# A recommendation tower on one core: a zero-filled TensorE start, K loads tied to slots, and twelve pairs in six matmuls

## The chip, the cores and the metric

The kernel runs on one core of a Trainium2 chip. The metric is the device time of the whole program in microseconds (us), the median of three runs. TensorE (PE), VectorE (DVE), ScalarE (ACT) and GpSimd (POOL) compute; SyncE (SP) issues DMAs. TensorE's clock has two levels in this profile, 1.2 and 2.4 GHz, shown as a granted share of 0.5 and 1.0.

## What is computed

For 2048 samples, 32 embedding rows of 64 numbers are looked up. For each of the 496 pairs of fields a 64x64 matrix K is put between the two embeddings, which gives one number; 496 numbers and 16 dense inputs go through a three-layer perceptron. Everything is float32.

```python
e = jnp.stack([tbl_0[ids[:, 0]], ..., tbl_31[ids[:, 31]]], axis=1)
p = e[:, ROW_IDX]
q = e[:, COL_IDX]
z = jnp.einsum('bne,hne,bnh->bn', p, kernel, q)
h = jnp.concatenate([z, dense_ctx], axis=1)
h = jnp.maximum(h @ W_top1 + b_top1, 0.0)
h = jnp.maximum(h @ W_top2 + b_top2, 0.0)
y = h @ W_top3
```

## The kernel before

The batch is cut into 16 tiles of 128 samples. The fields form four groups of eight, and `plan` (line 55) writes the 496 pairs as 32 slots, in a fixed order that is the same for every tile. So there are 512 steps. A slot is of one of four kinds. "cross" and "turned" slots hold 16 pairs between a new pair of fields and an older group; "first" holds 16 pairs and "second" the last 12 pairs inside one group. K is 8 MB and stays in SBUF (`kst`) once it is loaded, one DMA for each slot, 256 KB or 192 KB.

**A step.** TensorE multiplies embeddings, turned by a transpose (`eT`), with the slot's part of K into one of three PSUM buffers (`T_RING`), lines 600 and 612, with halves x = 0 and x = 1 in the two halves of the rows and of the buffer. VectorE multiplies the result by the other embedding (lines 469 to 495). The sums over 64 are then taken by VectorE (line 508) and ScalarE (line 415), or for turned slots by TensorE in bursts (line 632). TensorE waits for the multiplication three steps back (`mult_done`) and VectorE for the products (`t_ready`). A logical float32 matmul is two MATMUL instructions in the trace, a transpose is one. A "second" slot has, in each half, runs of one, two, one and two fields j that share a field i, so 4 matmuls a half.

**Fields and transposes.** GpSimd gathers one field for 128 samples with one indirect DMA (line 350). In tile 0, two gathers complete a stack, TensorE transposes it (line 547) and ScalarE copies it out of PSUM (line 384). From slot 2 to slot 5 each step is preceded by one such transpose and copy. In later tiles eight fields are transposed at once, just ahead of use (`TR_STEP`, at steps -4, -1, 2 and 15 of the tile). A gather for tile 1, field f, waits until f multiplications of tile 0 are done.

**Start of the program.** SyncE's queue holds, in order: the indices of tile 0; the 32 K loads, each of which from slot 2 on may wait for a stack of gathers; after slot 6's load the indices of the other tiles; then two loads of dense inputs; then, when all gathers of tile 0 have landed, the weights of the perceptron (1.5 MB). On GpSimd's queue the identity matrix that the transposes need is finished (line 368) after the first eight gathers. The perceptron is first needed at step 41, the dense inputs at step 15, by the first sum burst.

Of the kernel before, what the change touches and what calls it, by code (L numbers as in the profile page):

```python
# [5 lines left out]
ALU = mybir.AluOpType  # L6
# [6 lines left out]
P = 128  # L13
BANK = 512
GF = 8
# [3 lines left out]
TURNED_RING = 8  # L19
# [19 lines left out]
         "cross0 cross1 turned2 cross0 turned1 turned2 cross0 cross1 turned2 cross0 turned1 turned2 first second")  # L39
PAUSE_AFTER = 4  # L40
EVAC_LEAD_0 = 3
EVAC_LEAD = 1
DVE_SHARE = {"cross": 6, "first": 8, "second": 8}
LAST_SHARE = {30: 9, 31: 11}
K_LEAD = 3
MIXED_CROSS = (0, 1, 3)
TR_STEP = (-4, -1, 2, 15)
# [7 lines left out]
def plan(fields):  # L55

    slots = []
    for h in range(fields // GF):
        f = [GF * h + x for x in range(GF)]
        n = 0  # L60
        for word in ORDER[h].split():
            if word[:-1] in ("cross", "turned"):
                kind, g, a = word[:-1], int(word[-1]), n // h
                new, old = f[2 * a:2 * a + 2], [GF * g + x for x in range(GF)]
                n += 1
                if kind == "cross":
                    slots.append(((kind, g, h, a), [[(new[x], j) for j in old] for x in (0, 1)]))
                else:
                    slots.append(((kind, g, h, a), [[(i, j) for i in old[x::2] for j in new] for x in (0, 1)]))
            elif word == "first":  # L70
                slots.append(((word, h, h, GS - 1), [[(i, j) for i in (f[x], f[x + 2]) for j in f[4:8]] for x in (0, 1)]))
            else:

                slots.append(((word, h, h, GS - 1),
                              [[(f[i + 4 * k], f[j + 4 * k]) for k in (0, 1) for i, j in ((2, 1), (0, 2), (0, 3))],
                               [(f[i + 4 * k], f[j + 4 * k]) for k in (0, 1) for i, j in ((1, 0), (3, 1), (3, 2))]]))
    return slots


def bank_of(kind, x):  # L80

    return 1 - x if kind == "second" else x


def placed(kind, halves):

    return halves[1] + halves[0] if kind == "second" else halves[0] + halves[1]

# [37 lines left out]
def dlrm_tower(nc, dense, ids, tables, W1, b1, W2, b2, W3, KT, out):  # L126
# [88 lines left out]
    with ctx:  # L215
# [39 lines left out]
        z_zero = sem("z_zero")  # L255
        ones_0 = sem("ones_0")
        ones_1 = sem("ones_1")
        paused = sem("paused")
# [38 lines left out]
        def _(sp):  # L297
# [12 lines left out]
            for s in range(NS):  # L310
                stack = GS * SLOTS[s][0][2] + SLOTS[s][0][3] - K_LEAD
                if SLOTS[s][0][2] > 0 and (stack < 0 or SLOTS[s][0][2:] != SLOTS[s - 1][0][2:]):
                    sp.wait_ge(gathered_0[max(0, stack)], 16 * 2)
                load_k(s)
                if s == first_own[1]:
                    sp.dma_start(idx[:, 1:TILES, :], ids[P:B, :].rearrange("(t p) f -> p t f", p=P)).then_inc(idx_rest, 16)
            sp.wait_ge(z_zero, 1)
            load_dense(0)
            load_dense(1)
            sp.wait_ge(gathered_0[STACKS - 1], 16 * 2)  # L320
            sp.dma_start(w1[:, :, :], W1.rearrange("(k p) m -> p k m", p=P)).then_inc(weights_in, 16)
# [19 lines left out]
        def _(pool):  # L341
# [19 lines left out]
            nc.gpsimd.memset(ident[:, :], 0.0).then_inc(ident_0, 1)  # L361
            nc.gpsimd.memset(z[:, :, ZB * P:KC * P], 0.0).then_inc(z_zero, 1)
            for f in range(GF):
                gather(0, f)
                if f % PAUSE_AFTER == PAUSE_AFTER - 1:
                    keep_apart(f // PAUSE_AFTER)
            pool.wait_ge(ident_0, 1)
            nc.gpsimd.affine_select(out=ident[:, :], in_=ident[:, :], compare_op=ALU.not_equal, fill=1.0,  # L368
                                    base=0, pattern=[[-1, P]], channel_multiplier=1).then_inc(ident_1, 1)
            for f in range(GF, NF):  # L370
                gather(0, f)
# [85 lines left out]
        def _(dve):  # L457
            def multiply(t, s):
# [33 lines left out]
                else:  # L492

                    rights = bass.AP(right.tensor, right.offset, [list(right.ap[0]), [D, 2], [4 * D, 2], [1, 3 * D]])
                    last = nc.vector.tensor_tensor(p.rearrange("p x (k m) h -> p x k (m h)", k=2),  # L495
                                                   ts[:, :, 0:6, :].rearrange("p x (k m) h -> p x k (m h)", k=2), rights, ALU.mult)
                last.then_inc(mult_done, 1)

            def reduce(t, some):
# [8 lines left out]
                nc.vector.tensor_reduce(bass.AP(to.tensor, to.offset, [list(to.ap[0]), [by, len(some)], [1, k]]), p, AX_X, ALU.add).then_inc(dve_reduced, 1)  # L508

            nc.vector.memset(ones[:, :], 0.0).then_inc(ones_0, 1)  # L510
            dve.wait_ge(ones_0, 1)
# [26 lines left out]
        def _(pe):  # L538
# [48 lines left out]
            def products(t, s):  # L587
# [20 lines left out]
                for x, i, m, w in order:  # L608
                    rows = slice(x * D, x * D + D)
                    assert i % 2 == x  # L610
                    bank = bank_of(kind, x) * BANK
                    last = nc.tensor.matmul(T[:, s_ring(t, s), bank + m * D:bank + (m + w) * D],  # L612
# [3 lines left out]
            def sum_burst(t, n):  # L616
# [17 lines left out]
                last.then_inc(summed, 1)  # L634

            pe.wait_ge(ident_1, 1)
            for n, *use in uses_at.get(-1, []):
                use_bank(n, *use)
            for at in range(STEPS):
                products(at // NS, at % NS)  # L640
                for n, *use in uses_at.get(at, []):
                    use_bank(n, *use)
# [91 lines left out]
```

## Time and profile before

| | before |
|---|---|
| median of 3 runs | 984.89 us (983.32 to 985.63) |
| the profiled execution, its own time | 986.65 us |
| span of its instructions | 984.8 us |
| mean granted share of TensorE's clock | 0.957 |
| TensorE / weight load / VectorE / ScalarE / GpSimd busy | 84% / 55% / 75% / 74% / 50% |

The timeline lists instructions of one engine in order of time, merged where they follow each other: start, length, line, operation, count, and in brackets the idle time before and what ended it. "remote" and "issue" there mean that the trace shows nothing that ended the wait. The ends of matmuls are modelled. The table of stretches gives, for each, the busy time of every engine, the granted clock, the share of time that the 16 DMA engines are busy, and GB/s.

### The profile page before, as it was taken

The numbers are of one execution on the slowest core, as the hardware profiler recorded it, in microseconds if no ns is written. First come the engines' busy times: TensorE is split into PE (matmuls) and PEld (weight loads), VectorE is DVE, ScalarE is ACT, GpSimd is POOL, SyncE is SP. The second block draws the span as 40 slices with busy tenths as digits, with TensorE's granted clock in tenths as the row PEclk, the third lists the DMA queues.
The fourth block names the chain that finished last, engine by engine and source line by source line (L and its number), as shares of the span: only waits on it lengthen the run. The fifth ranks groups of instructions, "written<-read, shape, count | busy, mean of one in ns | idle before, by whom it ended". The sixth has DMA issues, their size and how long they took to land.

```text
span 984.8 us, 23068 instructions
## 1 busy us (share of the span) xinstructions
PE 826.3 (84%) x7700; PEld 545.4 (55%) x7700; DVE 734.2 (75%) x679; ACT 731.8 (74%) x5535; POOL 488.4 (50%) x527
## 2 busy tenths in 40 slices
PE   2277889888998989888899898898889888898898
PEld 2155556554665656556566465555556555555666
DVE  0157878877777787788777787786877778788876
ACT  0157887877778787787777778786877878778785
POOL 7745555554555555455455455454545555555100
PEclk9569999989999999999999899998999999999999
DMA  4821111101011111101111011110101111111000
GB/s 124 262 82 21 21 19 20 22 18 21 17 21 20 19 21 20 20 19 20 19 21 19 19 20 20 19 21 17 22 18 19 21 20 19 19 20 21 10 1 1
DMA packets 29048, 28.38 MB, mean 29 GB/s; under 512 B 15609, under 2 KB 16642, under 8 KB 28930
## 3 DMA queue, kind: packets, MB, share of 16 engines
q0 software_dynamic: 16384, 16.81, 9.3%
q1 hardware_dynamic: 12546, 10.11, 3.5%
q8 instruction: 61, 1.00, 0.4%
q14 instruction: 57, 0.47, 0.2%
HBM read 26.87 MB, written 0.01 MB: 27 GB/s over the span
## 4 chain that ended last, share of the span: by engine, by line
PE 66%; issue 13%; DVE 10%; ACT 6%; another core or an unknown queue 2%; POOL 1%; DMA 0%; DVEq 0%; POOLq 0%
PE T L612 27%; PE T L600 17%; PE psZ L632 10%; PE psE L559 7%; ACT prod L415 6%; DVE prod_t L469 4%; PE psE L547 3%; DVE prod L487 3%; DVE z L508 2%; DVE prod L490 1%; POOL E L350 1%; PE psZ L627 1%; PE psE L554 0%; DVE prod L495 0%
## 5 line engine op out<-in xcount | busy, mean ns | idle before, releaser
L415 ACT ACTIVATE prod<-prod 128x64 f32<-128x64 f32 x2684 | 643.1, 242 | 99.8 <-DVE prod L487 51.4
L350 POOL DMA_INDIRECT E<-tbl,idx x512 | 483.0, 943 | 433.1 <-DVE prod_t L469 169.1
L415 ACT ACTIVATION_READ_ACCUMULATOR prod<-prod 128x1 f32 x2684 | 504.9, 188 | 12.7 <-issue 12.1
L612 PE MATMUL T<-kst,eT 64*128 64x512 f32 (+3 forms) x2304 | 352.7, 429 | 57.9 <-issue 27.7
L469 DVE TENSOR_TENSOR prod_t<-T,eT 128x1024 f32<-128x1024 f32 x192 | 232.7, 1219 | 139.8 <-remote 61.6
L600 PEld LDWEIGHTS T<-eT,kst 64*128 64x128 f32 x3072 | 205.3, 196 | 135.4 <-issue 66.2
L600 PE MATMUL T<-eT,kst 64*128 64x128 f32 x3072 | 231.8, 289 | 51.4 <-issue 25.4
L487 DVE TENSOR_TENSOR prod<-T,E 128x1024 f32<-128x1024 f32 x192 | 231.2, 1217 | 36.6 <-remote 12.6
L612 PEld LDWEIGHTS T<-kst,eT 64*128 64x128 f32 x2304 | 178.9, 193 | 130.4 <-issue 71.5
L508 DVE TENSOR_REDUCE z<-prod 128x12 f32<-128x768 f32 (+2 forms) x161 | 168.2, 1045 | 0.0
L632 PE MATMUL psZ<-prod_t,ones 128*32 128x256 f32 x1536 | 121.8, 383 | 22.9 <-issue 21.3
L384 ACT ACTIVATE eT<-psE 128x512 f32<-128x512 f32 (+1 forms) x73 | 39.4, 539 | 101.1 <-PE psE L547 51.9
L490 DVE TENSOR_TENSOR prod<-T,E 128x1024 f32<-128x1024 f32 x64 | 78.0, 1219 | 41.5 <-PE T L612 29.8
L632 PEld LDWEIGHTS psZ<-prod_t,ones 128*32 128x32 f32 x1536 | 55.8, 109 | 82.8 <-issue 58.1
L495 DVE TENSOR_TENSOR prod<-T,E 128x768 f32<-128x768 f32 x64 | 60.9, 951 | 24.0 <-remote 11.9
L559 PE MATMUL psE<-zT,w 128*128 128x256 f32 (+1 forms) x256 | 65.0, 400 | 0.0
L547 PE MATMUL psE<-ident,E 128*128 128x128 f32 x256 | 47.0, 301 | 14.4 <-POOL ident L368 14.0
L559 PEld LDWEIGHTS psE<-zT,w 128*128 128x128 f32 x256 | 47.3, 203 | 21.1 <-issue 15.1
L547 PEld LDWEIGHTS psE<-ident,E 128*128 128x128 f32 x256 | 28.6, 146 | 29.6 <-POOL ident L368 14.0
L559 PE MATMUL psE<-h1T,w 128*128 128x256 f32 (+1 forms) x128 | 30.2, 379 | 0.0
L559 PEld LDWEIGHTS psE<-h1T,w 128*128 128x128 f32 x128 | 22.1, 190 | 9.8 <-issue 6.1
L394 ACT ACTIVATE h2T<-psE,b2c 128x256 f32<-128x256 f32 (+1 forms) x16 | 7.2, 451 | 16.1 <-PE psE L559 10.7
(41 smaller groups left out, 84.3 us busy)
## 6 DMA issues: line engine op xcount, KB each, us to landing
E<-tbl,idx POOLq DMA_INDIRECT x512, 2.5
kst<-K_T SPq DMA_DIRECT2D x28, 256.0 KB, 2.7
w<-W_top SPq DMA_DIRECT2D x1, 1024.0 KB
kst<-K_T SPq DMA_DIRECT2D x4, 192.0 KB, 2.8
w<-W_top SPq DMA_DIRECT2D x1, 512.0 KB
z<-dense_ctx SPq DMA_DIRECT2D x16, 8.0 KB
idx<-ids SPq DMA_DIRECT2D x1, 240.0 KB
y_out_dram<-y SPq DMA_DIRECT2D x7, 1.0 KB
```

The costliest lines, as they stand in the source:

```text
L350: nc.gpsimd.indirect_dma_start(out=E[:, u, f, :], out_offset=None, in_=tables[f], in_offset=bass.IndirectOffsetOnAxis(ap=idx[:, t, f:f + 1 ...
L415: last = nc.scalar.activation(x, x, ACT.Copy, accum_out=z[:, t % 2, Z_COLUMNS[s][m]:Z_COLUMNS[s][m] + 1])
L469: nc.vector.tensor_tensor(place_turned(t, s).rearrange("p (q b) -> p q b", b=P), T[:, s_ring(t, s), :].rearrange("p (q b) -> p q b", b=P), ...
L487: last = nc.vector.tensor_tensor(p, ts, right.unsqueeze(1).broadcast_to([P, 2, GF, D]), ALU.mult)
L490: last = nc.vector.tensor_tensor(place(t, s).rearrange("p (k m) -> p k m", k=4), T[:, s_ring(t, s), :].rearrange("p (k m) -> p k m", k=4), ...
L495: last = nc.vector.tensor_tensor(p.rearrange("p x (k m) h -> p x k (m h)", k=2), ts[:, :, 0:6, :].rearrange("p x (k m) h -> p x k (m h)", ...
L508: nc.vector.tensor_reduce(bass.AP(to.tensor, to.offset, [list(to.ap[0]), [by, len(some)], [1, k]]), p, AX_X, ALU.add).then_inc(dve_reduced, 1)
L547: last = nc.tensor.transpose(psE[:, at * P:(at + 1) * P], E[:, t % 2, f:f + 2, :].rearrange("p f h -> p (f h)"), ident[:, :])
L559: last = nc.tensor.matmul(o, w(k), src[:, k, :], start=(k == 0), stop=(k == blocks - 1))
L600: last = nc.tensor.matmul(T[:, s_ring(t, s), x * BANK + m * P:x * BANK + (m + 1) * P], kst[rows, at + m * P:at + (m + 1) * P], eT[rows, t ...
L612: last = nc.tensor.matmul(T[:, s_ring(t, s), bank + m * D:bank + (m + w) * D], eT[rows, t % 2, i // 2, :], kst[rows, at + m * D:at + (m + ...
L632: last = nc.tensor.matmul(psZ[c * QUAD:(c + 1) * QUAD, 0:2 * P], ones[:, QUAD - 2 - 2 * k:2 * QUAD - 2 - 2 * k], p[:, 2 * c * P:(2 * c + 2 ...
```

## The change

- At the start VectorE clears 512 columns of `prod_t`, and TensorE multiplies these zeros 22 times (128 rows, 256 columns) before its first transpose, and once more after each of the products of steps 1 to 4 (`warm_up`).
- The identity is finished ahead of all gathers and of the clearing of `z`.
- The load of K for slot s > 10 also waits until step s - 11 has its products (`K_AHEAD`).
- The dense inputs are loaded after slot 6 of K, behind the indices.
- The perceptron's weights wait for the products of all 32 slots of tile 0, no longer for the gathers.
- A "second" slot has its pairs in another order: three runs of two fields in each half, so 6 matmuls where there were 8. VectorE's multiplication becomes two instructions, of 512 and 256 elements for each partition. The halves are no longer swapped in the buffer; the columns of W1 follow on the host.

```diff
+WARM_UP = {-1: 22, 1: 1, 2: 1, 3: 1, 4: 1}
+K_AHEAD = 10
-                              [[(f[i + 4 * k], f[j + 4 * k]) for k in (0, 1) for i, j in ((2, 1), (0, 2), (0, 3))],
-                               [(f[i + 4 * k], f[j + 4 * k]) for k in (0, 1) for i, j in ((1, 0), (3, 1), (3, 2))]]))
+                              [[(f[i], f[j]) for i, j in ((2, 0), (2, 1), (4, 5), (4, 6), (0, 1), (0, 3))],
+                               [(f[i], f[j]) for i, j in ((3, 1), (3, 2), (5, 6), (5, 7), (7, 4), (7, 6))]]))
...
+                if s > K_AHEAD:
+                    sp.wait_ge(t_ready, s - K_AHEAD)
                 load_k(s)
                 if s == first_own[1]:
                     sp.dma_start(idx[:, 1:TILES, :], ...).then_inc(idx_rest, 16)
-            sp.wait_ge(z_zero, 1)
-            load_dense(0)
-            load_dense(1)
-            sp.wait_ge(gathered_0[STACKS - 1], 16 * 2)
+                    sp.wait_ge(z_zero, 1)
+                    load_dense(0)
+                    load_dense(1)
+            sp.wait_ge(t_ready, NS)
             sp.dma_start(w1[:, :, :], W1.rearrange("(k p) m -> p k m", p=P)).then_inc(weights_in, 16)
...
             nc.gpsimd.memset(ident[:, :], 0.0).then_inc(ident_0, 1)
-            nc.gpsimd.memset(z[:, :, ZB * P:KC * P], 0.0).then_inc(z_zero, 1)
-            for f in range(GF):
-                gather(0, f)
-                if f % PAUSE_AFTER == PAUSE_AFTER - 1:
-                    keep_apart(f // PAUSE_AFTER)
             pool.wait_ge(ident_0, 1)
             nc.gpsimd.affine_select(out=ident[:, :], ...).then_inc(ident_1, 1)
-            for f in range(GF, NF):
+            nc.gpsimd.memset(z[:, :, ZB * P:KC * P], 0.0).then_inc(z_zero, 1)
+            for f in range(NF):
...
-                    rights = bass.AP(right.tensor, right.offset, [list(right.ap[0]), [D, 2], [4 * D, 2], [1, 3 * D]])
-                    last = nc.vector.tensor_tensor(p.rearrange("p x (k m) h -> p x k (m h)", k=2),
-                                                   ts[:, :, 0:6, :].rearrange("p x (k m) h -> p x k (m h)", k=2), rights, ALU.mult)
+                    nc.vector.tensor_tensor(p[:, :, 0:4, :].rearrange("p x (k m) h -> p x k (m h)", k=2),
+                                            ts[:, :, 0:4, :].rearrange("p x (k m) h -> p x k (m h)", k=2),
+                                            rights(0, (D, 2), (5 * D, 2), (1, 2 * D)), ALU.mult)
+                    last = nc.vector.tensor_tensor(p[:, :, 4:6, :], ts[:, :, 4:6, :], rights(1, (3 * D, 2), (2 * D, 2), (1, D)), ALU.mult)
...
+            nc.vector.memset(prod_t[:, TURNED_RING - 1, 0:BANK], 0.0).then_inc(zeros_0, 1)
...
+            def warm_up(n):
+
+                for _ in range(n):
+                    nc.tensor.matmul(psZ[:, 0:2 * P], prod_t[:, TURNED_RING - 1, 0:P], prod_t[:, TURNED_RING - 1, P:3 * P], start=True, stop=True)
+
+            pe.wait_ge(zeros_0, 1)
+            warm_up(WARM_UP[-1])
             pe.wait_ge(ident_1, 1)
...
             for at in range(STEPS):
                 products(at // NS, at % NS)
+                warm_up(WARM_UP.get(at, 0))
```

## Rows read from the trace of the kernel before

**Rows 1.** The page: busy time by engine, granted clock by fortieths, chain by engine.

```profile
PE 826.3 (84%) x7700; PEld 545.4 (55%) x7700; DVE 734.2 (75%) x679; ACT 731.8 (74%) x5535; POOL 488.4 (50%) x527
...
PEclk9569999989999999999999899998999999999999
...
PE 66%; issue 13%; DVE 10%; ACT 6%; another core or an unknown queue 2%; POOL 1%; DMA 0%; DVEq 0%; POOLq 0%
```

**Rows 2.** Timeline of TensorE's matmuls in the first 106 us.

```profile
14.01 0.90 PE L547 MATMUL psE<-ident,E 128*128 128x128 f32 x3 [14.01 <-POOL ident L368]
...
16.56 3.67 PE L612 MATMUL T<-kst,eT 64*128 64x256 f32 x24 [0.78 <-ACT eT L384]
...
23.29 2.03 PE L600 MATMUL T<-eT,kst 64*128 64x128 f32 x16 [2.81 <-issue]
...
33.19 2.08 PE L612 MATMUL T<-kst,eT 64*128 64x512 f32 x4 [7.47 <-issue]
...
48.80 2.08 PE L600 MATMUL T<-eT,kst 64*128 64x128 f32 x16 [7.47 <-issue]
...
58.67 2.08 PE L600 MATMUL T<-eT,kst 64*128 64x128 f32 x16 [0.41 <-ACT eT L384]
...
67.92 1.13 PE L612 MATMUL T<-kst,eT 64*128 64x512 f32 x4 [0.41 <-issue]
...
101.94 2.20 PE L612 MATMUL T<-kst,eT 64*128 64x256 f32 x24 [0.24 <-DVE prod_t L469]
...
105.62 0.66 PE L547 MATMUL psE<-ident,E 128*128 128x128 f32 x4
```

**Rows 3.** Timeline of VectorE: its multiplications of steps 0, 2 and 5.

```profile
18.68 1.23 DVE L490 TENSOR_TENSOR prod<-T,E 128x1024 f32<-128x1024 f32 x1 [17.50 <-PE T L612]
...
32.09 1.22 DVE L469 TENSOR_TENSOR prod_t<-T,eT 128x1024 f32<-128x1024 f32 x1 [8.23 <-remote]
...
57.06 1.22 DVE L469 TENSOR_TENSOR prod_t<-T,eT 128x1024 f32<-128x1024 f32 x1 [10.23 <-remote]
```

**Rows 4.** Stretches of tile 0: busy time by engine, clock, DMA share, GB/s.

```profile
16.00:18.00 2.00, 1.44 (x7) 1.31 (x9) 0.00 (x0) 0.41 (x1) 1.39 (x3) 1.00 0.55 151
...
20.00:29.00 9.00, 2.92 (x22) 2.11 (x20) 0.96 (x1) 0.28 (x1) 7.01 (x9) 0.69 0.98 275
...
38.00:47.00 9.00, 2.48 (x5) 0.71 (x5) 1.50 (x2) 2.18 (x17) 7.20 (x9) 0.50 0.99 322
...
51.00:56.00 5.00, 2.77 (x18) 2.68 (x16) 0.00 (x0) 1.17 (x5) 2.13 (x3) 0.50 0.95 323
...
68.00:101.00 33.00, 25.75 (x283) 17.72 (x283) 26.21 (x25) 25.38 (x205) 17.68 (x19) 1.00 0.11 20
```

**Rows 5.** GpSimd: identity, second gather of tile 1, and landing of gathers.

```profile
13.65 0.30 POOL L368 TENSOR_SCALAR_AFFINE_SELECT ident<-ident 128x128 f32<-128x128 f32 x1
...
47.81 0.94 POOL L350 DMA_INDIRECT E<-tbl,idx  x1 [0.30 <-issue]
...
DMA to landing us min/median/max: 2.4/2.5/2.6
```

**Rows 6.** SyncE's queue: the last 25 loads of K, and the dense inputs.

```profile
19.54 24.10 SPq L299 DMA_DIRECT2D kst<-K_T  x25
44.12 1.42 SPq L303 DMA_DIRECT2D z<-dense_ctx  x2
```

**Rows 7.** VectorE: "second" multiplications (line 495), and two long ones in a row.

```profile
L495 DVE TENSOR_TENSOR prod<-T,E x64: 947/949/960, 22.9 to 973.6; 128x768 f32<-128x768 f32 x64
...
434.05 2.35 DVE L469 TENSOR_TENSOR prod_t<-T,eT 128x1024 f32<-128x1024 f32 x2
```

**Rows 8.** TensorE at 444 us: a turned slot, then "first" and "second".

```profile
443.80 1.16 PE L600 MATMUL T<-eT,kst 64*128 64x128 f32 x16
444.79 1.92 PE L612 MATMUL T<-kst,eT 64*128 64x256 f32 x24
...
444.79 1.03 PE L612 MATMUL T<-kst,eT 64*128 64x256 f32 x8
```

More of the change, by code:

```diff
@@ L74, in plan @@
                 slots.append(((word, h, h, GS - 1),
-                              [[(f[i + 4 * k], f[j + 4 * k]) for k in (0, 1) for i, j in ((2, 1), (0, 2), (0, 3))],
-                               [(f[i + 4 * k], f[j + 4 * k]) for k in (0, 1) for i, j in ((1, 0), (3, 1), (3, 2))]]))
-    return slots
[L80 to L87, printed above, removed]
+                              [[(f[i], f[j]) for i, j in ((2, 0), (2, 1), (4, 5), (4, 6), (0, 1), (0, 3))],
+                               [(f[i], f[j]) for i, j in ((3, 1), (3, 2), (5, 6), (5, 7), (7, 4), (7, 6))]]))
+    return slots
 def runs(pairs):
@@ L256, in dlrm_tower @@
         ones_0 = sem("ones_0")
+        zeros_0 = sem("zeros_0")
         ones_1 = sem("ones_1")
@@ L492, in multiply, with rights @@
                 else:
-                    rights = bass.AP(right.tensor, right.offset, [list(right.ap[0]), [D, 2], [4 * D, 2], [1, 3 * D]])
-                    last = nc.vector.tensor_tensor(p.rearrange("p x (k m) h -> p x k (m h)", k=2),
-                                                   ts[:, :, 0:6, :].rearrange("p x (k m) h -> p x k (m h)", k=2), rights, ALU.mult)
+                    def rights(f, *steps):
+                        return bass.AP(right.tensor, right.offset + f * D, [list(right.ap[0]), *map(list, steps)])
+                    nc.vector.tensor_tensor(p[:, :, 0:4, :].rearrange("p x (k m) h -> p x k (m h)", k=2),
+                                            ts[:, :, 0:4, :].rearrange("p x (k m) h -> p x k (m h)", k=2),
+                                            rights(0, (D, 2), (5 * D, 2), (1, 2 * D)), ALU.mult)
+                    last = nc.vector.tensor_tensor(p[:, :, 4:6, :], ts[:, :, 4:6, :], rights(1, (3 * D, 2), (2 * D, 2), (1, D)), ALU.mult)
                 last.then_inc(mult_done, 1)
@@ L610, in products @@
                     assert i % 2 == x
-                    bank = bank_of(kind, x) * BANK
+                    bank = x * BANK
                     last = nc.tensor.matmul(T[:, s_ring(t, s), bank + m * D:bank + (m + w) * D],
@@ L718 @@
     W1z = np.empty_like(W1)
-    for s, ((kind, *_), halves) in enumerate(slots):
-        W1z[columns[s]] = W1[[number(i, j) for i, j in placed(kind, halves)]]
+    for s, (_, halves) in enumerate(slots):
+        W1z[columns[s]] = W1[[number(i, j) for half in halves for i, j in half]]
     W1z[dense_at] = W1[pairs:]
```

## The prediction, made before the changed kernel was run

> **What bounds the kernel now.** I read the page first. No engine is full: TensorE is busy for 84% of the span and carries 66% of the chain, with 13% more put down to "issue" [rows 1]. The fortieths of the clock show that the start is unlike the rest: the second and third digits are 5 and 6, nearly all others 9 [rows 1]. A slice is 24.6 us, so this lies between 25 and 74 us. Hence the timeline of TensorE there, row by row.
>
> Tile 0's products start at 16.56 (step 0), step 2 at 23.29, step 3 at 33.19, step 5 at 48.80, step 8 at 58.67, step 12 at 67.92, and tile 1 (step 32) at 101.94 [rows 2]. From step 12 to step 32 a step takes 34.0 / 20 = 1.70 us. Steps 2 to 4 take (48.80 - 23.29) / 3 = 8.5 us each. They are neither long nor short of data that the trace names: their products take 2.03 and 2.08 us, and two waits of 7.47 us ahead of steps 3 and 5 are "issue" [rows 2]. VectorE shows what they are. Step 2's products should be ready at 25.3, but its multiplication starts at 32.09; step 5's should be ready at 50.9, and it starts at 57.06 [rows 3]. So results of TensorE come 6 to 7 us late. The table of stretches says what else runs then: the DMA engines are busy for 98% of 20 to 29 us at 275 GB/s, for 99% of 38 to 47 us at 322 GB/s (K), and for 95% of 51 to 56 us at 323 GB/s (the perceptron's weights) [rows 4]. The 25 last loads of K are issued from 19.54 to 43.64 [rows 6], far ahead of use. Meanwhile the clock is at 1.2 GHz (granted 0.50), because the engine works 2 us and idles 7 [rows 4].
>
> The cause can be doubted, for a link in time is no proof. What speaks for it: during step 0 one slot of K is landing (151 GB/s, a DMA share of 0.55 from 16 to 18 us), and step 0's result is on time, 16.56 + 2.08 = 18.64 against 18.68 [rows 2 to 4]. One slot for a step of 1.70 us is 256 KB / 1.70 us = 154 GB/s, which is what the change makes of the load from slot 13 on.
>
> **The start, before step 0.** The identity leaves its place behind eight gathers (now done at 13.95 [rows 5]), but step 0 hardly moves: it needs the fourth stack, whose transpose is only possible when its gather has landed, and 14.01 to 14.91 are the other three [rows 2]. Later gathers come 0.3 to 0.5 us sooner. The clearing for the zeros lies on an idle VectorE. The 22 products are 44 instructions; four pairs with 256 columns take 1.03 us at 2.4 GHz [rows 8], so 0.21 to 0.26 us each, and twice that at 1.2 GHz: 9 to 11 us or 18 to 23 us in all. Started near 1.5 us, with a slow first part, I estimate that they end between 12 and 15. That fits under the gathers. Cost on the path: nothing; without this cover, 5 us (below). What they buy is that steps 0 and 1, 3.67 us now [rows 2], take about 1.9: 1.7 us less. The single products after steps 1 to 4 cost some 0.4 us each in a stretch that waits for a transpose and its copy anyway.
>
> **Tile 0, step by step.** Step 2 starts at 16.5 + 1.9 + 0.4 (a zero product) + 1.1 (transpose, copy, two handovers; now 0.5 and some 0.6) = 19.9, not 23.29. The load from 20 to 29 us stays: slots 7 to 12 of K wait for gathers alone, and the indices and now the dense inputs lie among them. So I don't take all of the late results away. Now they cost 23.29 - 20.23 - 0.9 = 2.2 ahead of step 2, and 32.09 - 25.32 = 6.8 behind it [rows 2, 3], 9 in all until the first 13 slots are in; I keep 5 of these 9 (bounds 0 and 9). Steps 2 to 4 otherwise need 2.1 each (1.13 of products, zeros, transpose and copy). Step 5 starts at 19.9 + 3 x 2.1 + 5 = 31.2 (now 48.80). Steps 5, 6 and 7 take 4.3 (2.1 and 2.2): step 8 at 35.5 (now 58.67). Four steps at 1.70 instead of 2.31: step 12 at 42.3. Twenty as now, 34.0: step 32 at 76.3, where it is 101.94. Gain 25.6.
>
> What is late next? K not: a slot is asked for ten steps, 17 us, before its use. The gathers: GpSimd's second gather of tile 1 starts at 47.81, one takes 0.94 + 0.30 us and lands after 2.5 [rows 5]. Step 34 transposes fields 16 to 23, so it needs the 24th: 47.3 + 22 x 1.24 + 2.5 = 77.1, where that transpose is at 105.62 now [rows 2]. No start can gain more than 28.5. By my sum it happens near 84, so the gathers just fit.
>
> **The weights.** Their 1.5 MB now burst at the start of tile 1, at 323 GB/s as before [rows 4], with nothing to pace them. In the kernel before they made step 5's result 57.06 - 50.88 = 6.2 late [rows 2, 3]. They will do the same to steps 32 to 35; bounds 0 (hidden in the wait for gathers) and 8 (the whole burst), and I charge 4. They are there some 8 us after step 32, well ahead of step 41. Queued behind this wait on SyncE are only stores and dense loads of later tiles. The dense inputs, now at 44.12 [rows 6], are due at step 15 and in at about 25: nothing. Gain of the start: 25.6 - 4 = 21.6.
>
> **"second" slots, 64 of them.** TensorE: "first" and "second" together take 1.92, the first 8 instructions 1.03, so "second" adds 0.89 for eight pairs, 0.11 a pair, though half of them are only 64 columns wide [rows 8]. If a pair costs 0.11 whatever its width, six cost 0.67: 0.22 less. If a pair of 128 columns costs 1.16 / 8 = 0.145 [rows 8], 0.02 less. VectorE: 768 elements take 0.949, 1024 take 1.22 [rows 3, 7], so 0.00106 an element; 512 and 256 would take 0.68 and 0.41, and two in a row save 2 x 1.22 - 2.35 = 0.09 [rows 7]. Together 1.00, which is 0.05 more; 0.15 if nothing overlaps. In sum TensorE loses 1 to 14 us and VectorE gains 3 to 10. TensorE carries 66% of the chain and VectorE 10% [rows 1]; taking these shares, -9 + 0.3 at best and -1 + 1 at worst, and where a slot of TensorE's time goes, the next wait is often VectorE ("first" at 101.94 waits for it [rows 2]). I take half of the best: -4.
>
> **The sum.** 21.6 + 4 = 25.6. Span 984.8 to 959.2; that execution's own time 986.65 to 961.0; it stood 1.8 above the median, so the median is 984.9 - 25.6 = 959.3 us.
>
> **Rivals.**
> - Late results aren't made by the DMA load, and stay. Then only the clock is gained: 1.7, four steps of 2.03 to 2.08 that take 1.13 (3.8), and 9.25 - 6.8 = 2.4 from step 8 to 12, in all 8. With 4 for "second": 973. For it: "issue" is 13% of the chain, 128 us [rows 1], and the start holds only some 21 of them, so TensorE has waits without a named cause in the later tiles too, where there is little DMA. Against it: the on-time step 0 and the on-time steps after 68 us, where the DMA share is 0.11 [rows 4].
> - All late results go, and the weights' burst hides under the wait for gathers: 28.5 + 8 = 36.5, 948. For it: 154 GB/s was harmless. Against it: the load from 20 to 29 us stays.
> - The slower side: K's load, now spread over all of tile 0, makes every step of it a little late. Steps 8 to 31 run free of it now. If they take 3.0 us with it, step 32 comes at 31.2 + 27 x 3.0 = 112.2, plus 4 for the weights, minus 4: 14.3 + 0 - 4 = 10 above, 995. It decides from (101.94 - 31.2) / 27 = 2.6 us a step, where they take 1.70 free and 8.5 under full load. The row of 16 to 18 us speaks against it, but it is one step.
> - The zeros don't raise the clock: 44 x 0.5 = 22 us, step 0 at about 24 in place of 16.56, and slow steps after it: 7 + 6 from the gain, 972.
>
> The first of these has a page behind it. The Trainium skill ("SBUF — State Buffer", section "SBUF: two separate sides") holds that engines and DMAs use separate ports and can't slow each other. By that rule the pacing of K would buy nothing and the time would be the 973 of that rival. The trace neither follows it nor refutes it: results are 6.8 us late beside 275 GB/s and on time beside 151.
>
> **How the numbers follow.** The forecast, 950 to 968, has 0.54. The larger gain 0.13, late results that stay 0.14, zeros without effect 0.06, no change 0.04, slower 0.09. The measurement can tell 0.2% (2 us). So faster 0.87, same 0.04, slower 0.09. The range takes in the bounds of what stays late (5 less, 4 more), of the weights (4 each way) and of "second" (5 less, 4 more), 14 down and 12 up if all come together; above, it reaches over the two rivals at 972 and 973: 945 to 976.
>
> **What would show it.** Clock at 1.0 from about 8 us on; step 0 still near 16.5; step 5 near 31, step 12 near 42, step 32 near 76; VectorE's multiplications starting within 0.2 us of the products' end once K comes slot by slot; a gap of some 4 us at the weights' burst; 6 matmuls in 0.67 us and two multiplications in 1.00; the transpose of step 34 near 84. The prediction is wrong if multiplications after 30 us still start microseconds late, if the zeros run past 15.3, or if the later tiles, which only the "second" slots touch, move by more than half a microsecond each.

## The result, and the profile after

The changed kernel takes 990.2 us (984.5 to 999.0), the kernel before 984.1 us beside it on the same chips: ratio 1.0065, 95% interval 1.0041 to 1.0088. Forecast were 959.3 us, and a range that ended at 976. The profiled execution took 987.1 us, its span is 985.2 us. That is 0.5 us from the profiled execution of before, so the two traces show where time moved, and the 6 us between the medians of 24 runs each can't be put to a place in them.

The page of the changed kernel, the parts that answer to [rows 1] (the clock and the DMA rate in fortieths of the span, 24.6 us each):

```profile
PE 827.7 (84%) x7496; PEld 534.7 (54%) x7496; DVE 738.0 (75%) x744; ACT 732.1 (74%) x5535; POOL 488.3 (50%) x527
...
PEclk9578999999999999999999999999999999999999
GB/s 111 100 121 91 85 18 19 21 20 20 21 18 20 21 20 19 20 20 19 20 20 19 22 19 18 20 19 18 22 20 18 20 20 19 19 19 21 11 2 1
```

The load did what it was meant to do: 91 and 85 GB/s stand where the page of before falls to 21. The clock is still low in the second to fourth digit. TensorE's timeline, as [rows 2]:

```profile
1.46 11.21 PE L635 MATMUL psZ<-prod_t 128*128 128x256 f32 x44 [1.46 <-DVE prod_t L505]
...
16.42 1.80 PE L608 MATMUL T<-kst,eT 64*128 64x256 f32 x20 [0.78 <-issue]
...
23.30 2.08 PE L596 MATMUL T<-eT,kst 64*128 64x128 f32 x16 [4.34 <-ACT eT L375]
25.31 1.22 PE L635 MATMUL psZ<-prod_t 128*128 128x256 f32 x2
...
40.32 2.08 PE L608 MATMUL T<-kst,eT 64*128 64x512 f32 x4 [13.57 <-issue]
...
49.50 2.08 PE L608 MATMUL T<-kst,eT 64*128 64x512 f32 x4 [5.74 <-issue]
...
55.89 2.08 PE L596 MATMUL T<-eT,kst 64*128 64x128 f32 x16 [2.95 <-issue]
...
60.76 1.16 PE L596 MATMUL T<-eT,kst 64*128 64x128 f32 x16 [0.41 <-issue]
...
67.90 1.13 PE L608 MATMUL T<-kst,eT 64*128 64x512 f32 x4 [2.16 <-ACT eT L375]
...
103.21 1.98 PE L608 MATMUL T<-kst,eT 64*128 64x256 f32 x20 [0.46 <-DVE prod_t L460]
...
106.90 0.65 PE L543 MATMUL psE<-ident,E 128*128 128x128 f32 x4
```

The zeros end at 12.67 and steps 0 and 1 take 1.80 instead of 3.67, as forecast. Then it goes wrong: steps 3, 5, 8, 12 and 32 start at 40.3, 55.9, 60.8, 67.9 and 103.2, where before had 33.2, 48.8, 58.7, 67.9 and 101.9 [rows 2]. What TensorE waits for is VectorE and ScalarE, and those wait for TensorE. VectorE's timeline (steps 1 to 4, as [rows 3]), then ScalarE's copies of the transposes for steps 2 and 3:

```profile
21.52 0.69 DVE L488 TENSOR_TENSOR prod<-T,E 128x512 f32<-128x512 f32 x1 [2.71 <-remote]
22.13 0.41 DVE L491 TENSOR_TENSOR prod<-T,E 128x256 f32<-128x256 f32 x1
37.11 1.23 DVE L460 TENSOR_TENSOR prod_t<-T,eT 128x1024 f32<-128x1024 f32 x1 [14.56 <-remote]
...
44.87 1.23 DVE L478 TENSOR_TENSOR prod<-T,E 128x1024 f32<-128x1024 f32 x1 [5.42 <-remote]
55.47 1.23 DVE L478 TENSOR_TENSOR prod<-T,E 128x1024 f32<-128x1024 f32 x1 [9.37 <-remote]
```

```profile
22.88 0.28 ACT L375 ACTIVATE eT<-psE 128x128 f32<-128x128 f32 x1 [6.61 <-remote]
39.94 0.28 ACT L375 ACTIVATE eT<-psE 128x128 f32<-128x128 f32 x1 [16.78 <-remote]
```

Step 2's products end at 23.30 + 2.08 = 25.38, and its multiplication starts at 37.11: 11.7 us late, and with it the copy of the next transpose, done on TensorE at 26.7. Steps 1 to 4 are 2.7, 11.7, 2.5 and 3.9 us late, 20.8 together (before: 2.7, 6.8, 1.8 and 4.7, and 6.2 at step 5: 22.1); late is what a multiplication starts after both its products' end and VectorE's previous instruction. "remote" says that the profile has no local event to show for the release. The trace also keeps the moments at which semaphores were raised. The one for step 2's products is stamped 37.08, some 0.02 us before VectorE starts, and the one for the transpose 39.92. So VectorE and ScalarE take a signal up at once; what comes late is the signal, or the write that it stands for. The stretches:

```profile
20.00:29.00 9.00, 3.44 (x19) 2.54 (x19) 1.02 (x2) 0.28 (x1) 7.01 (x9) 0.58 0.97 261
30.00:37.00 7.00, 0.00 (x0) 0.00 (x0) 0.00 (x0) 0.00 (x0) 5.62 (x7) 0.50 0.12 22
```

This row settles most of it. From 30 to 37 us no engine computes, K isn't loading either (a DMA share of 0.12, 22 GB/s), and a result that was ready at 25.4 doesn't arrive. The only thing at work is GpSimd, 5.62 of 7 us: its indirect gathers, 0.94 us each with 0.3 between, and after every fourth a clearing that makes this 0.7.

So two theories went into the experiments. **D**, the prediction's: DMA load makes results late. **G**: while GpSimd issues indirect gathers back to back, results of TensorE and ScalarE don't reach the engines that wait for them, and they come when it pauses. Every run stands beside runs of before on the same chip; chips differ (before took 983 to 988 us on some and 963 to 964 on two), so across chips I compare ratios. "Late in a tile" is the sum of the lateness of its multiplications, where it is over 0.4 us.

### The profile page after: what moved, and what is told of

It reads as the page before. It is cut to its first block, busy times and chain, and to the rows that moved or that the text cites. A ratio compares the mean times of both kernels' runs of the same rounds, so it can differ in the third digit from the quotient of the medians.

```text
span 985.2 us, 22731 instructions
## 1 busy us (share of the span) xinstructions
PE 827.7 (84%) x7496; PEld 534.7 (54%) x7496; DVE 738.0 (75%) x744; ACT 732.1 (74%) x5535; POOL 488.3 (50%) x527
## 4 chain that ended last, share of the span: by engine, by line
PE 59%; DVE 12%; issue 11%; ACT 10%; another core or an unknown queue 7%; POOL 1%; DMA 0%; DVEq 0%
PE T L608 22%; PE T L596 16%; PE psZ L628 10%; ACT prod L406 9%; PE psE L555 7%; DVE prod_t L460 3%; DVE prod L478 3%; DVE z L503 3%; PE psE L543 2%; DVE prod L481 1%; DVE prod L488 1%; DVE prod L491 1%; POOL E L345 1%; PE psZ L623 1%
## 5 line engine op out<-in xcount | busy, mean ns | idle before, releaser
L608 PE MATMUL T<-kst,eT 64*128 64x512 f32 (+2 forms) x2048 | 334.4, 444 | 63.4 <-issue 28.9
L596 PEld LDWEIGHTS T<-eT,kst 64*128 64x128 f32 x3072 | 202.7, 195 | 137.1 <-issue 67.5
L608 PEld LDWEIGHTS T<-kst,eT 64*128 64x128 f32 x2048 | 159.7, 190 | 136.9 <-issue 71.4
L628 PE MATMUL psZ<-prod_t,ones 128*32 128x256 f32 x1536 | 125.1, 386 | 28.5 <-issue 27.2
L488 DVE TENSOR_TENSOR prod<-T,E 128x512 f32<-128x512 f32 x64 | 43.7, 683 | 17.1 <-PE T L608 7.6
L555 PEld LDWEIGHTS psE<-h1T,w 128*128 128x128 f32 x128 | 22.1, 190 | 9.8 <-issue 6.1
L491 DVE TENSOR_TENSOR prod<-T,E 128x256 f32<-128x256 f32 x64 | 26.5, 414 | 0.0
```

The costliest lines, as they stand in the source:

```text
L488: nc.vector.tensor_tensor(p[:, :, 0:4, :].rearrange("p x (k m) h -> p x k (m h)", k=2), ts[:, :, 0:4, :].rearrange("p x (k m) h -> p x k ( ...
L555: last = nc.tensor.matmul(o, w(k), src[:, k, :], start=(k == 0), stop=(k == blocks - 1))
L596: last = nc.tensor.matmul(T[:, s_ring(t, s), x * BANK + m * P:x * BANK + (m + 1) * P], kst[rows, at + m * P:at + (m + 1) * P], eT[rows, t ...
L628: last = nc.tensor.matmul(psZ[c * QUAD:(c + 1) * QUAD, 0:2 * P], ones[:, QUAD - 2 - 2 * k:2 * QUAD - 2 - 2 * k], p[:, 2 * c * P:(2 * c + 2 ...
```

## Experiments

**1. Tile 0 without indirect gathers**, in the kernel before: all 32, and the clearings between them, replaced by plain loads of 128 rows on SyncE. No lookup is made for tile 0.

```diff
+ def direct(t, f):
+     u, g = t % 2, f // GF
+     sp.dma_start(E[:, u, f, :], tables[f][P * (t % 4):P * (t % 4) + P, :]).then_inc(gathered[u][g] if t else gathered_0[f // 2], 16)
...
- gather(0, f)
```

> The kernel before, with the 32 gathers of tile 0 replaced by 32 plain loads of the same size on SyncE's queue (rows of the table in order, so the embeddings of tile 0 are not the looked-up ones); GpSimd issues nothing in tile 0 but the gathers of tile 1, as its multiplications allow. Theory G: TensorE's and ScalarE's results come late while GpSimd issues indirect gathers back to back. Then the multiplications of steps 1 to 5 start within 1 us of the end of their products, although K still loads at about 300 GB/s, and step 32 starts 20 us or more earlier than 101.9 us; about 960. Theory D (the one of the prediction): the DMA load makes them late. Then steps 1 to 5 are 2 to 7 us late as before, and the time stays within 5 us of 984.

952.4 us, ratio 0.966 (0.960 to 0.972). VectorE's multiplications of steps 2, 3 and 4, and the stretch beside them:

```profile
14.79 1.22 DVE L472 TENSOR_TENSOR prod_t<-T,eT 128x1024 f32<-128x1024 f32 x1 [1.90 <-PE T L603]
...
17.69 1.23 DVE L490 TENSOR_TENSOR prod<-T,E 128x1024 f32<-128x1024 f32 x1 [0.55 <-PE T L615]
20.58 1.22 DVE L490 TENSOR_TENSOR prod<-T,E 128x1024 f32<-128x1024 f32 x1 [1.67 <-issue]
```

```profile
20.00:30.00 10.00, 8.19 (x62) 6.61 (x62) 5.05 (x5) 6.76 (x53) 5.06 (x6) 0.99 1.01 303
```

With all of K still loading at 303 GB/s, the products of steps 2 to 4 end at 14.76, 17.65 and 20.55 and are taken up within 0.05 us. TensorE is busy for 8.2 of 10 us. (The row has the granted clock at 0.99, but the products in it take 2.08 us, as they do at 1.2 GHz in [rows 2]; the trace's record of the clock begins at 26.5 us only.) Late in tile 0: 5.2 us instead of 24.1, the first after GpSimd has begun tile 1's gathers, six in a row. D has fallen. The Trainium skill ("SBUF — State Buffer", section "SBUF: two separate sides") says that DMAs and engines can't slow each other there; this row agrees.

**2. Tiles 1 to 15 without indirect gathers**, same edit there, with the same waits for the multiplications.

> The kernel before, with the gathers of tiles 1 to 15 replaced by plain loads of the same size on SyncE's queue, with the same waits for multiplications (rows in order, so the embeddings of tiles 1 to 15 are not the looked-up ones); tile 0 is as it was. Theory G: the late multiplications of the later tiles, some 10 us for each tile, go away, and a tile takes about 52 us as tile 15 does (which has no gathers beside it), not 58: 14 tiles by 6 us, about 900. Theory D: nothing changes by more than a few us, since the bytes and their times are the same: 984.

807.0 us, ratio 0.818 (0.813 to 0.822), twice what I had expected of G. Stretches of the kernel before, and of this one, 400 us each in the steady part (TensorE first):

```profile
400.00:800.00 400.00, 349.91 (x3268) 228.94 (x3266) 312.05 (x287) 312.39 (x2368) 205.80 (x219) 0.98 0.11 20
```

```profile
300.00:700.00 400.00, 395.95 (x4163) 272.99 (x4163) 391.71 (x364) 384.09 (x2994) 0.00 (x0) 1.00 0.11 25
```

4163 matmuls instead of 3268 in the same time, 99% busy: from tile 2 to tile 15 a tile takes (741.2 - 140.8) / 13 = 46.2 us, where it takes (920.5 - 158.4) / 13 = 58.6. No multiplication is late in these tiles, where before had 10.2 us in each. Nor is it VectorE that gathers slow down: its long multiplications last 1.22 us with them and without. Indirect gathers cost this kernel 12 us a tile, not a word of which stood in my prediction.

**3. Tile 0's gathers spaced**: each waits until the one before has landed.

```diff
+ if t == 0 and f > 0:
+     pool.wait_ge(gathered_0[(f - 1) // 2], 16 * ((f - 1) % 2 + 1))
```

> The kernel before; in tile 0 each gather also waits until the one before it has landed, so GpSimd pauses for about 1.5 us after each. Theory G: multiplications of tile 0 start at most 1 to 1.5 us late, because results are let go in each pause, though the gathers need some 85 us in all and bound tile 0 near its 102 us. Theory D: steps beside K's load are 2 to 7 us late as before. The total says little, the lateness of steps 1 to 8 decides.

1030.0 us, ratio 1.044: gathers now start 2.6 to 4.9 us apart and bound tile 0. But none of the multiplications of steps 0 to 21 is more than 0.11 us late. K's load runs beside them, though thinner than before (64 to 160 GB/s in the stretches from 20 to 90 us), since its slots wait for gathers; that the full load is harmless rests on experiment 1. Then tile 1's gathers begin, unspaced, and step 23's products end at 104.17. VectorE, GpSimd at the end of its 24 gathers in a row, and a stretch between:

```profile
106.88 1.23 DVE L471 TENSOR_TENSOR prod_t<-T,eT 128x1024 f32<-128x1024 f32 x1 [2.31 <-remote]
130.14 1.22 DVE L471 TENSOR_TENSOR prod_t<-T,eT 128x1024 f32<-128x1024 f32 x1 [22.04 <-remote]
```

```profile
129.87 0.94 POOL L352 DMA_INDIRECT E<-tbl,idx  x1 [0.30 <-issue]
131.64 0.94 POOL L352 DMA_INDIRECT E<-tbl,idx  x1 [0.83 <-issue]
```

```profile
110.00:130.00 20.00, 0.00 (x0) 0.00 (x0) 0.00 (x0) 0.00 (x0) 15.12 (x17) 0.50 0.15 26
```

One result is held for 22 us beyond VectorE's own work, through a run of gathers that never pauses. For 20 of them no engine computes and the DMA share is 0.15. That gathers in a row hold results is shown in both directions: spaced, on time; in a row, held.

The other half of G, that results come when GpSimd pauses, holds only as a rule. This one comes at 130.14, inside the gather of 129.87, and step 2's in the changed kernel (37.11) inside that of 36.61. And a hold can outlast the gathers. In the changed kernel step 4's result is ready at 51.58 and taken up at 55.47, across a stretch in which GpSimd issues no gather and the DMA share is 0.06:

```profile
51.16 0.95 POOL L345 DMA_INDIRECT E<-tbl,idx  x1 [0.30 <-issue]
56.96 0.94 POOL L345 DMA_INDIRECT E<-tbl,idx  x1 [4.86 <-DVE prod L478]
```

```profile
52.10:55.40 3.30, 0.84 (x3) 0.22 (x1) 0.00 (x0) 0.00 (x0) 0.00 (x1) 0.50 0.06 11
```

That is 3.3 us after GpSimd's last gather; step 5's in the kernel before comes 3.3 us after its last, too (57.06 against 53.74), so the weights that load beside it aren't needed for that part. What in a gather holds results (its issue on GpSimd, its transfers or their signals) no run separates.

**4. The changed kernel with tile 0's gathers as plain loads** (edit of 1).

> The changed kernel, with the 32 gathers of tile 0 replaced by plain loads of the same size on SyncE's queue (the embeddings of tile 0 are not the looked-up ones). Theory G: with the late results of tile 0 gone, the start does what the prediction said: clock at 2.4 GHz from the start, step 12 near 42 us, step 32 near 76 us; compared with the same replacement in the kernel before, the clock is granted earlier and the time is up to 8 us less. Theory D: K is paced in the changed kernel and results are still late, so something else is needed: no change against the changed kernel's 990.

957.2 us, ratio 0.971 (0.966 to 0.977). The start is what the prediction described: TensorE's timeline, steps 0, 2, 5 and 8:

```profile
14.79 1.80 PE L615 MATMUL T<-kst,eT 64*128 64x256 f32 x20 [0.78 <-ACT eT L382]
...
17.79 1.16 PE L603 MATMUL T<-eT,kst 64*128 64x128 f32 x16 [0.46 <-ACT eT L382]
...
25.15 1.16 PE L603 MATMUL T<-eT,kst 64*128 64x128 f32 x16 [0.41 <-issue]
...
28.64 1.16 PE L603 MATMUL T<-eT,kst 64*128 64x128 f32 x16 [0.54 <-ACT eT L382]
```

Step 32 comes at 71.1 (forecast 76.3). But experiment 1, with none of the change, has it at 73.1, and in the end is no slower (0.966 against 0.971, the intervals overlap). All but 2 us of that gain was never the change's to make: it belongs to the gathers' absence.

**5 and 6. The halves of the change.** The kernel before with the new "second" slots alone, and the change without them.

> The kernel before with the new 'second' slots alone (6 matmuls, two multiplications). If the slower time of the whole change comes from VectorE's split: 4 to 8 us slower than before. If the 'second' slots are neutral and the start costs it: within 2 us of before. The prediction had it 4 us faster.

> The changed kernel with the old 'second' slots, so the start alone: zeros, identity first, K tied to slots, dense inputs early, weights late. If the start costs the time: 4 to 8 us slower than before. If it is the 'second' slots: within 2 us. The prediction had it 21.6 us faster, which the trace of the changed kernel already speaks against (step 32 came 1.3 us later).

"second" alone 1.0041 (1.0017 to 1.0065), the start alone 1.0035 (1.0011 to 1.0059). Neither helps, and they add up to the whole (1.0065) within their intervals. The parts of "second" in the changed kernel, VectorE's two groups and a TensorE stretch with "first" and "second" (1.92 in 24 instructions before, [rows 8]):

```profile
L488 DVE TENSOR_TENSOR prod<-T,E 128x512 f32<-128x512 f32 x64 | 43.7, 683 | 17.1 <-PE T L608 7.6 <-remote 5.1 <-PE T L596 4.3
...
L491 DVE TENSOR_TENSOR prod<-T,E 128x256 f32<-128x256 f32 x64 | 26.5, 414 | 0.0
```

```profile
448.73 1.70 PE L608 MATMUL T<-kst,eT 64*128 64x256 f32 x20
```

TensorE gains 0.22 a slot. Over the some 50 pairs of slots from tile 1 on in which it doesn't wait, "second" adds 0.67 to "first", where it added 0.89 (medians): what the prediction's best case had. VectorE's two overlap by 0.08 (21.52 to 22.54 for step 1, above), so they take 1.02 where one took 0.95 [rows 7]: 0.07 more.

**7 and 8. Two parts of the start taken back** from the changed kernel: K's ties to the slots (and the weights wait for the last gather again), and the zero products.

```diff
- if s > K_AHEAD: sp.wait_ge(t_ready, s - K_AHEAD)
- sp.wait_ge(t_ready, NS)
+ sp.wait_ge(gathered_0[STACKS - 1], 16 * 2)
```

```diff
- WARM_UP = {-1: 22, 1: 1, 2: 1, 3: 1, 4: 1}
+ WARM_UP = {-1: 0}
```

> The changed kernel without the ties of K to slots and with the weights waiting for the gathers as before. If tying K (and the weights' burst in tile 1) is what costs, this is 2 to 6 us faster than the changed kernel (984 to 988). If gathers alone make results late, K's pacing is worth nothing in tile 0 and the weights' burst in tile 1 some 2 us.

> The changed kernel without any product of zeros. If the zeros cost: they stand ahead of the transpose in steps 1 to 4, each two instructions at 1.2 GHz, and hold it back; then this is 1 to 5 us faster than the changed kernel. If they buy clock: steps 0 and 1 take 3.4 us again in place of 1.8 and it is 1 to 2 us slower.

1.0109 (1.0064 to 1.0153) and 1.0082 (1.0051 to 1.0113): neither differs from the changed kernel's 1.0065 beyond the intervals. Whether they are worth 1 or 3 us stays open.

**9 to 11. Real gathers, paced.** All gathers stay; after every third one GpSimd clears its 128x512 buffer twice. Base is the change's start with the old "second".

```diff
- if f % PAUSE_AFTER == PAUSE_AFTER - 1: keep_apart(f // PAUSE_AFTER)
+ for _ in range(2):          # in keep_apart
+     pool.wait_ge(paused, pauses[0]); nc.gpsimd.memset(pause[:, :], 0.0).then_inc(paused, 1)
+ if f >= 7 and (f - 7) % 3 == 0: keep_apart()         # tile 0
+ if t < 2 and f % 3 == 3 - 1: keep_apart()          # tile 1; in all tiles without t < 2; pairs with 2 for 3
```

> The changed kernel with the old "second" slots, and with GpSimd's gathers of tiles 0 and 1 paced: after every third one (from the eighth of tile 0 on) two clearings of 0.54 us in a row, a pause of about 1.35 us, where there was one clearing of 0.54 us after every fourth in tile 0 and none in tile 1. All is computed. Theory G (TensorE's and ScalarE's results are held back while GpSimd issues indirect gathers back to back, and come when it pauses for 1.3 us or more): the results of steps 1 to 30 are late by 5 us in all or less in place of 26; step 5 near 32 (53 in the unpaced version), tile 1 at 82 to 88 us in place of 106; 965 to 978 us, ratio 0.985. Theory D (the load of K makes them late): a pause of GpSimd changes nothing but the gathers' own time, which grows by 0.35 us each: tile 1 no earlier than 102, 985 to 995 us.

> The same pauses after every third gather in all tiles. All is computed. G: runs of more than three gathers no longer exist, so no result is held for more than some 4 us; the gathers allow 32 x 1.25 + 10.7 x 1.1 = 52 us a tile, where a tile takes 58 now and 46 without any indirect gather: 54 to 58 us a tile, 910 to 970 us in all. If held time is set by the number of gathers and not by how they are grouped: tiles of 58 to 61 us from tile 2 on, 975 to 1010 us. D: as p_tri01 or slower, since the pauses only take time.

> As p_tri01 with the pause after every second gather of tiles 0 and 1. All is computed. G: results of tile 0 later by 3 us at most each and by 3 us in all; but a gather now takes 1.8 us on average, so the 24th of tile 1 is in at 14 + 48 x 1.8 + 2.5 = 103 us and the transpose of step 34 waits for it: about as p_tri01 or up to 12 us slower than it. D: as p_tri01's D, 990 to 1000 us.

Tiles 0 and 1 only: 0.996 (0.993 to 0.999), which misses the forecast of 0.985; with pairs 1.004. All tiles: **0.949** (0.945 to 0.953), the first version well below both kernels, with everything computed. In the version that paces tiles 0 and 1 by threes, tile 1 starts at 79.1, late results in tile 0 are 7 us instead of 26, and then the gathers are the bound, as the prediction's cap of 28.5 said. TensorE's transposes of step 34:

```profile
90.09 1.09 PE L554 MATMUL psE<-ident,E 128*128 128x128 f32 x4 [6.88 <-DMA E<-tbl,idx]
```

**12. One multiplication for "second"**: experiment 5 with VectorE's single one of 768 elements, so that some pairs are multiplied by other fields.

```diff
- nc.vector.tensor_tensor(p[:, :, 0:4, :].rearrange("p x (k m) h -> p x k (m h)", k=2),
-                         ts[:, :, 0:4, :].rearrange("p x (k m) h -> p x k (m h)", k=2),
-                         rights(0, (D, 2), (5 * D, 2), (1, 2 * D)), ALU.mult)
- last = nc.vector.tensor_tensor(p[:, :, 4:6, :], ts[:, :, 4:6, :], rights(1, (3 * D, 2), (2 * D, 2), (1, D)), ALU.mult)
+ last = nc.vector.tensor_tensor(p.rearrange("p x (k m) h -> p x k (m h)", k=2),
+                                ts[:, :, 0:6, :].rearrange("p x (k m) h -> p x k (m h)", k=2),
+                                rights(0, (D, 2), (4 * D, 2), (1, 3 * D)), ALU.mult)
```

> The kernel before with the new "second" slots on TensorE (six matmuls of 128 columns), but with one multiplication of 768 elements a slot on VectorE, as before, in place of two of 512 and 256; it multiplies some pairs by other fields than the reference has, so its output is another. If the split on VectorE is what makes "second" slower (0.683 + 0.414 = 1.10 us in place of 0.95, 9.3 us in all), the ratio is 0.996 to 1.001, below the 1.0041 of the version with two multiplications. If TensorE's new order is what costs, it stays at 1.004.

1.0022 (1.0002 to 1.0042). It lies between the two expectations; the split may be half of the 1.0041, but the intervals overlap. Not settled. What it does show: TensorE's saving alone, which is all that is left of the change here (a "first" and a "second" in 1.70 us), makes the kernel no faster.

```profile
457.08 1.70 PE L605 MATMUL T<-kst,eT 64*128 64x256 f32 x20
```

**13 to 16. What of the change is worth anything once holds are short?** The pauses after every third gather in all tiles, in the kernel before, under the change's start, and under the whole change (the edit of 9 to 11, without `t < 2`); and after every fourth (4 for 3).

> The kernel before with nothing of the change, only GpSimd's pauses after every third gather in all tiles (as p_tri_all). All is computed. G: most of what p_tri_all gained (0.949) is the pauses' own work, so 0.945 to 0.965. If instead the change's start was needed for it, 0.975 or more.

> p_tri_all once more beside the other two (start of the change, old "second", pauses): 0.949 again. Against b_tri_all it gives what the change's start is worth once results aren't held for long: if the hold is what ate the predicted gain, 8 to 20 us less than b_tri_all (ratio lower by 0.008 to 0.02); if the start's parts are worth nothing by themselves, within 0.003 of b_tri_all.

> The whole changed kernel, new "second" slots too, with the same pauses. All is computed. Against p_tri_all2 it gives the price of "second" under pauses: by the runs so far (1.0041 alone) 0.002 to 0.006 above it; by the prediction's sum 0.004 below it.

> As p_tri_all with the pause after every fourth gather. All is computed. Held stretches grow from some 4.5 to 5.8 us, the free share falls: 0.955 to 0.975. If only the gathers' rate counted (fewer pauses, 1.53 us a gather in place of 1.62) it would be faster than p_tri_all.

0.9524 (0.9485 to 0.9562), 0.9538 (0.950 to 0.958) and 0.9547 (0.951 to 0.959), all on one chip: the start is worth nothing with short holds either, where I had expected 8 to 20 us. Step 32 starts at 81.4 in the kernel before with pauses and at 86.0 under the change's start. TensorE's timeline there, with a zero product at 1.2 GHz between steps 3 and 4:

```profile
24.59 2.08 PE L619 MATMUL T<-kst,eT 64*128 64x512 f32 x4 [0.41 <-issue]
26.60 1.22 PE L646 MATMUL psZ<-prod_t 128*128 128x256 f32 x2
...
28.45 2.08 PE L619 MATMUL T<-kst,eT 64*128 64x512 f32 x4 [0.41 <-issue]
```

Steps are 3.86 us apart there, and 2.90 (24.26, 27.16) without zeros between. Every fourth gather: 0.975 (0.970 to 0.979). The gathers' rate alone would have made this one faster, so it doesn't set the time. Longer holds are the likely cause (late in tile 0: 20.6 us instead of 11.8 under the start), but over the whole kernel this measure doesn't show them (115.7 instead of 123.4).

**17 and 18. Length of the gap, and pairs**, both from the kernel before with pauses (13): one clearing in place of two, and a pause after every second gather.

```diff
- for _ in range(2):
+ for _ in range(1):
```

```diff
- if f % 3 == 3 - 1: keep_apart()
+ if f % 2 == 2 - 1: keep_apart()
```

> b_tri_all with one clearing of 0.54 us in place of two after every third gather, so a gap of 0.7 to 0.8 us in place of 1.3. All is computed. Results passed gaps of up to 1.1 us unreleased in the traces, so under G such gaps give little: 0.98 to 1.005. If the pattern of the gathers (threes) is what helps and not the length of the gap, or if fewer and shorter pauses are simply cheaper: 0.955 or less.

> b_tri_all with the pause after every second gather. All is computed. G: no result held for more than 3.2 us, but a gather now takes (2.5 + 1.1) / 2 = 1.8 us on average, 57.6 us a tile and no room to catch up: gathers become the bound, 0.96 to 0.99, slower than b_tri_all. If the held time alone counted: below 0.95.

0.996 (0.993 to 1.000) with one clearing: the same groups of three, half the pause, and nearly all of the gain is gone. GpSimd and VectorE in it:

```profile
24.37 0.94 POOL L350 DMA_INDIRECT E<-tbl,idx  x1 [0.30 <-issue]
25.31 0.54 POOL L361 MEMSET pause<- 128x512 f32 x1
26.02 0.95 POOL L350 DMA_INDIRECT E<-tbl,idx  x1 [0.17 <-issue]
```

```profile
29.54 1.23 DVE L473 TENSOR_TENSOR prod_t<-T,eT 128x1024 f32<-128x1024 f32 x1 [6.12 <-remote]
...
56.42 1.23 DVE L473 TENSOR_TENSOR prod_t<-T,eT 128x1024 f32<-128x1024 f32 x1 [19.22 <-remote]
```

and in 13, with two clearings:

```profile
26.05 0.94 POOL L350 DMA_INDIRECT E<-tbl,idx  x1 [0.30 <-issue]
26.98 1.13 POOL L361 MEMSET pause<- 128x512 f32 x2
28.27 0.95 POOL L350 DMA_INDIRECT E<-tbl,idx  x1 [0.16 <-issue]
```

```profile
21.70 1.22 DVE L473 TENSOR_TENSOR prod_t<-T,eT 128x1024 f32<-128x1024 f32 x1 [0.96 <-PE T L604]
...
32.60 1.23 DVE L473 TENSOR_TENSOR prod_t<-T,eT 128x1024 f32<-128x1024 f32 x1 [2.11 <-PE T L604]
```

A gap of 26.02 - 25.31 = 0.71 us mostly lets nothing through (step 5 is held to 56.4, through three of them), one of 28.27 - 26.99 = 1.28 mostly does. Late in tile 0: 26.5 against 8.1 us. Over the whole kernel the two are alike by this measure (122.7 and 123.2), so outside tile 0 lateness doesn't explain why one gains 5% and the other hardly anything. That the length of the pause matters rests on the two ratios; where the later tiles gain is open. With pairs, results are late by 33 us in the whole kernel instead of 123, yet the ratio is 0.976 (0.971 to 0.982): the gathers are the bound now, as GpSimd and the transfers show in its chain.

```profile
PE 59%; POOL 11%; issue 10%; DVE 10%; DMA 5%; ACT 4%; SPq 0%; DVEq 0%; POOLq 0%
```

So the best found is the kernel before plus two clearings after every third gather: 0.952, or 0.949 with the change's start on another chip.

## Why the prediction was wrong

**Right.** Step 0 unmoved (16.56 to 16.42), steps 0 and 1 in 1.9 (1.80), zeros ending between 12 and 15 (12.67), six matmuls in 0.67 and two multiplications in 1.00 (0.67 and 1.02), the gathers as the next bound once tile 0 is fast (experiment 9).

**The step that failed** is the one from [rows 4]: "what else runs then", K's load, taken as the cause of results 6 to 7 us late. It gave 17.6 of the 25.6 us (all but the 8 for the clock). The term that stood for it, 5 us of lateness kept in steps 2 to 4, measured 18.1 (11.7, 2.5 and 3.9). The runs put GpSimd's gathers in its place: without them 5.2 of tile 0's 24.1 us of lateness are left, with K at 303 GB/s. Pacing K removed nothing: late in tile 0 are 24.1 us before, 23.8 in the changed kernel and 25.1 in experiment 7, where K isn't paced. Where in tile 0 the time is lost shifts from run to run (step 2: 6.8, 11.7 and 18.8). The same table had GpSimd busy for most of each late stretch, and I gave that column no thought, since an engine at 50% of the span looks idle. The on-time step 0, which I read as "151 GB/s is harmless", spoke no more for D than for G: gathers ran beside it, too, and it is on time in both kernels. Why the hold let it through, no run shows.

**The rival that held** was the first, "late results aren't made by the DMA load, and stay" (chance 0.14, 973 us). Its evidence, 128 us of "issue" in tiles with little DMA, was the better clue; even its 8 us for the clock came to nothing: step 12 is at 67.9 in both, so its 973 was 17 us too low. The slower-side rival (K makes every step a little late) is refuted by experiment 1. The kernel is slower for other reasons, about half of it by "second" and half by the start (experiments 5 and 6); which part of the start costs it isn't shown.

**Single zero products**, "some 0.4 us each in a stretch that waits anyway": 1.22 at the low clock, and 0.96 a step longer where nothing is held (13 against 14).

**"second"**, forecast at -4 us: alone it costs 0.41%, +4 us. Both sizes that went into it were right. TensorE saves 0.22 a slot, 14 us in all; the page fits that, its 827.7 us for TensorE hold 15.6 of zero products, and without these it is 14.2 less than before. VectorE has 0.07 x 64 = 4.5 us more work (738.0 instead of 734.2). The step that failed is the weighting: I took TensorE's share of the chain, 66%, of its 14 us and VectorE's 10% of its loss. Experiment 12 keeps TensorE's saving and takes VectorE's loss away, and is not faster than before (1.0022). So what TensorE saves there is waited out again. That it is waited out in held results is argued, not shown: with short holds, too, the new "second" buys nothing (0.9547 against 0.9538).

**The weights' burst**, charged at 4 on steps 32 to 35: up to step 34 nothing (3.69 from step 32 to step 34's transpose, 3.68 before), to step 35 1.1 us (111.63 - 103.21 = 8.4, before 109.27 - 101.94 = 7.3). Tile 1 takes 58.6 us instead of 56.5, but in experiment 5, which has no burst there, it takes 58.5 as well, so this is no measure of the burst. Its price stays open.

## What to carry to other kernels

When an engine's results arrive late and the profile names no releaser, list everything that runs in that stretch, the quiet engine too, and look for a stretch in which the suspect is absent: 30 to 37 us did that here without an experiment. Try indirect gathers on GpSimd in short groups with a real pause between; of the groupings tried, three and 1.3 us were best here. With four, or with a pause of 0.7, the kernel was slower and more was held in tile 0; with two the gathers became the bound. A saving on an engine can come to nothing however large the engine's share of the chain (experiment 12): time the saving alone before counting on it. And an edit that removes a stall's supposed cause should be priced with the stall merely moved.

## What the runs showed of the hardware that I had not expected

- While GpSimd issues indirect gathers with 0.3 us between them, signals of TensorE come late, the longest 22 us beyond VectorE's own work (experiment 3); ScalarE's, too (two sums that it had finished in the kernel before are signalled 2.8 and 3.7 us late, at 43.41 and 53.32). The waiting engine starts 0.02 us after the signal's stamp. In such stretches instructions of TensorE and ScalarE that wait for nothing in the trace also stand up to 2.5 and 1.2 us apart (before, 50 to 57 us); why, no run shows.
- Of 230 signals of TensorE in the kernel before that come over 0.6 us late, 179 come in a gap between gathers, 51 during a gather. Gaps of 0.7 to 0.8 us mostly don't release them, 1.3 us mostly does; after a long run they came 3.3 us behind its last gather. GpSimd's clearings don't hold results (experiment 13 has more of them, and is faster).
- Without indirect gathers TensorE is 99% busy and a tile takes 46.2 us instead of 58.6.
- K's load at 303 GB/s made no result late (experiment 1).
- The price differs between chips: the kernel before took 963 and 964 us on two and 983 to 988 on others.
